# Second pass of a binary convolution block: the kept pairs beside steps 0, 1, 3, 4, 6 and 7 in place of 0 to 5

## The diff under test

The six kept pairs are attached to steps 0, 1, 3, 4, 6 and 7. Half 0 of a kept pair is worked on in its step and half 1 at the start of the next one, on ScalarE and VectorE, and its store is issued in its step's turn on SyncE. Steps 2, 5 and 8 finish a kept pair and start none; steps 3 and 6 start one and finish none. The computation is the same. GpSimd's loads stand as they were; their waits count added parts, which now come at other times.

```diff
+        KEPT_STEP = (0, 1, 3, 4, 6, 7)
+        kept_after = {t + 1: n for n, t in enumerate(KEPT_STEP)}
+        kept_in = {t: n for n, t in enumerate(KEPT_STEP)}
...
-                if t < KEEPS:
-                    if t == 1:
+                if t in kept_in:
+                    n = kept_in[t]
+                    if n == 1:
                         sp.wait_ge(added_kept, parts_before(1) + PARTS // 2)
                         store("kept", 1, out_pairs[2 * kept_index(1) + 1], kept_x(1), 0, HALF)
-                    sp.wait_ge(added_kept, parts_before(t + 1))
-                    store("kept", t, out_pairs[2 * kept_index(t) + 1], kept_x(t), HALF if t < 2 else 0)
+                    sp.wait_ge(added_kept, parts_before(n + 1))
+                    store("kept", n, out_pairs[2 * kept_index(n) + 1], kept_x(n), HALF if n < 2 else 0)
...
@@ ScalarE @@
-                    elif g == 0 and t <= KEEPS:
-                        half_of_kept(t - 1, 1)
-                    elif 0 < t < KEEPS:
-                        half_of_kept(t, 0)
+                    elif g == 0 and t in kept_after:
+                        half_of_kept(kept_after[t], 1)
+                    elif g == 1 and t and t in kept_in:
+                        half_of_kept(kept_in[t], 0)
...
@@ VectorE @@
-                elif t <= KEEPS:
-                    half_of_kept(t - 1, 1)
+                elif t in kept_after:
+                    half_of_kept(kept_after[t], 1)
                 swap_next(t, 1)
                 add_step(t, 1)
-                if 0 < t < KEEPS:
-                    half_of_kept(t, 0)
+                if t and t in kept_in:
+                    half_of_kept(kept_in[t], 0)
```

## The program it belongs to

```python
def _gn(v, G=32, eps=1e-05):            # 64 channels in 32 groups of two
    g = v.reshape(B_, G, C_ // G, H_, W_)
    return ((g - mean(g)) / sqrt(var(g) + eps)).reshape(v.shape)

xa = sign(_gn(x))
wq = sign(wc) * alpha                   # wc: w less its mean over inputs, clipped; alpha = mean |wc|
y  = conv3x3(xa, wq, padding=1) + b
y  = (y - mean(y)) * rsqrt(var(y) + EPS)   # per channel, over the whole batch
y  = y * gamma + beta
return x + relu(y)
```

## Baseline

| | us |
|---|---|
| time before, median of 3 runs | 229.17 (228.0 to 230.21) |
| the profiled execution's own time | 230.1 |
| its span in the profile | 228.3 |
| busy in the span: PE / VectorE / ScalarE | 175.0 / 177.4 / 179.5 |
| second pass, first relu to last add | 136.2 to 224.5 |
| bytes read and written in HBM | 32.41 MB and 25.69 MB |

### Its profile

One profiled execution on the slowest core, in us unless ns is written; L12 is line 12 of the kernel. 1 busy time (PEld: TensorE's weight loads), 2 busy tenths in 40 slices (PEclk: granted clock), 3 DMA queues, 4 the chain that ended last, 5 costly groups with the idle time before them and its releaser, 6 DMA issues.

```text
span 228.3 us, 8171 instructions
## 1 busy us (share of the span) xinstructions
PE 175.0 (77%) x3770; PEld 124.6 (55%) x3770; DVE 177.4 (78%) x314; ACT 179.5 (79%) x123; POOL 2.8 (1%) x10
## 2 busy tenths in 40 slices
PE   0297299898989999899999956764887575687960
PEld 0245156575655867567879634553566354566840
DVE  2752935979889797988976998876897999995743
ACT  2376919989898998989655629999989999977650
POOL 1000000000000000000000000010000000000000
PEclk9999769999999999999999997999599999999996
DMA  5969999999997000000000004679999999999676
GB/s 180 421 255 423 402 405 341 393 372 357 405 348 267 15 3 4 0 6 4 3 3 3 3 0 174 251 225 382 428 413 422 427 424 422 427 429 390 281 299 264
DMA packets 6577, 58.61 MB, mean 257 GB/s; under 512 B 1168, under 2 KB 1168, under 8 KB 2576
## 3 DMA queue, kind: packets, MB, share of 16 engines
q1 hardware_dynamic: 5968, 51.68, 55.8%
q0 software_dynamic: 576, 6.42, 7.5%
HBM read 32.41 MB, written 25.69 MB: 255 GB/s over the span
## 4 chain that ended last, share of the span: by engine, by line
PE 33%; DVE 27%; ACT 24%; DMA 9%; issue 4%; SPq 1%; DVEq 0%
PE ps L556 33%; DMA x_all<-in_x_dram 9%; ACT ps L350 8%; DVE stats_stage L439 8%; ACT signs L268 6%; DVE x_all L516 6%; ACT y_kept L326 5%; DVE stats_stage L434 3%; ACT x_all L288 2%; DVE sums L373 2%; ACT y_kept L293 2%; DVE swapped L396 2%; DVE swapped L395 2%; DVE halves L475 2%; DVE x_all L498 1%
## 5 line engine op out<-in xcount | busy, mean ns | idle before, releaser
L556 PE MATMUL ps<-signs,w_taps 64*64 64x392 bf16 x2592 | 170.1, 335 | 36.2 <-DVE x_all L516 24.1
L556 PEld LDWEIGHTS ps<-signs,w_taps 64*64 64x64 bf16 x2592 | 120.1, 109 | 82.2 <-issue 33.1
L556 PE MATMUL ps<-swapped,w_taps 64*64 64x392 bf16 x1152 | 107.8, 343 | 0.0
L268 ACT ACTIVATE signs<-x_all,neg_total 128x3136 bf16<-128x3136 f32 (+2 forms) x27 | 75.8, 2811 | 12.1 <-PE ps L556 10.3
L556 PEld LDWEIGHTS ps<-swapped,w_taps 64*64 64x64 bf16 x1152 | 63.6, 111 | 2.2 <-issue 2.2
L439 DVE BATCH_NORM_STATS2 stats_stage<-ps 128x6 f32<-128x392 f32 x80 | 39.7, 559 | 4.5 <-PE ps L556 3.9
L350 ACT ACTIVATE ps<-ps,shift,scale 128x784 f32<-128x784 f32 (+1 forms) x30 | 34.9, 1188 | 9.9 <-PE ps L556 8.4
L516 DVE TENSOR_TENSOR x_all<-x_all,ps 128x784 f32<-128x784 f32 (+1 forms) x30 | 36.4, 1242 | 5.7 <-ACT ps L350 5.0
L288 ACT ACTIVATE x_all<-x_all 128x2128 f32<-128x2128 f32 (+2 forms) x16 | 30.4, 1899 | 3.1 <-DMA x_all<-in_x_dram 3.1
L373 DVE TENSOR_REDUCE sums<-x_all 128x1 f32<-128x1008 f32 (+2 forms) x16 | 20.4, 1278 | 5.7 <-DMA x_all<-in_x_dram 5.7
L293 ACT ACTIVATE y_kept<-ps 128x1568 f16<-128x1568 f32 x12 | 17.7, 1472 | 8.5 <-PE ps L556 8.5
(11 more groups left out here) (44 smaller groups left out, 38.5 us busy)
## 6 DMA issues: line engine op xcount, KB each, us to landing
x_all<-in_x_dram SPq DMA_DIRECT2D x15, 1568.0 KB, 9.0
out_dram<-x_all SPq DMA_DIRECT2D x12, 1568.0 KB, 10.4
out_dram<-x_all SPq DMA_DIRECT2D x8, 784.0 KB, 4.6
x_all<-in_x_dram POOLq DMA_DIRECT2D x4, 1568.0 KB, 11.9
x_all<-in_x_dram SPq DMA_DIRECT2D x2, 784.0 KB, 5.5
y_kept<-in_L_conv_w_dram SPq DMA_DIRECT2D x2, 144.0 KB, 3.1
params<-in_L_conv_b_dram SPq DMA_DIRECT2D x2, 0.2 KB, 8.6
params<-in_L_conv_gamma_dram SPq DMA_DIRECT2D x2, 0.2 KB, 8.6
```

What stands on the lines that cost most here:

```text
L268: return nc.scalar.activation(signs[:, j, first + 1:end + 1, 1:W + 1], x_pair[:, first * W:end * W].rearrange("p (h w) -> p h w", w=W), AC ...
L556: return nc.tensor.matmul(ps[col:col + C, bank, 0:CHUNK], w_taps[row:row + C, tap, :], rows, start=(tap == 0), stop=(tap == TAPS * TAPS - 1))
```

## Expected

ScalarE was taken to set the second pass's pace wherever kept pairs are worked on. The step terms summed to about -0.2 us, giving 229.0 us, range 225.5 to 232.5.

## On the chip

Slower: a run takes 2.3% more time than it did.

The changed kernel took 234.46 us (median; 234.09 to 235.37) against 229.63 us for the kernel before: a ratio of 1.0228 with a 95% interval of 1.0163 to 1.0293. It is slower by about 2.3%, outside the forecast range of 225.5 to 232.5 us.

What follows compares the result with a forecast made beforehand.

Steps and rivals of the forecast that it cites:

- ScalarE sets the pace, 9.3 us a step with two kept halves: Second pass, where kept pairs are worked on: ScalarE's chain takes 9.3 us a step, each half costing 1.58 us.
- Nothing moves up to step 3's first relu: Second pass up to 166.26 us: no change, since that relu waits for a convolution at a low granted clock.
- The halves taken out of steps 2 and 3 give about 0: Steps 2 and 3, second pass: removed halves mostly leave ScalarE waiting for PE, about 0; 1.6 us each would give 226 us.
- Step 5 loses a half, 1.6 us: Step 5 of the second pass: one kept half fewer on ScalarE, forecast as -1.6 us.
- Step 6 keeps one half, so no change: Step 6 of the second pass: one kept half before and after, with no time change entered.
- Step 7 gets two halves, 9.3 us in place of about 8: Step 7 of the second pass: two kept halves where it had none, forecast as +1.3 us.
- Step 8 hides its half under PE, 0 to 0.5 us: Step 8 of the second pass: one half but no signs, 5.0 us of ScalarE hidden under PE, 0 to +0.5 us.
- DMA has room at the end: DMA queues in 209-228: 260 and 312 GB/s used, so the last kept store, 1.6 MB or 3.8 us, should fit.
- strongest way to a slower end: End of kernel: the final store queues behind kept stores by one store, 3.8 us, giving 233 us.

## Review

### Why the prediction was wrong

The main cause is that the change interrupts the kept work twice: the second half-slot of steps 2 and 5 and the first of steps 3 and 6 are left empty. Each interruption goes with about half of what was lost. With only one of them left, at either place, the kernel took 232.6 us, by the ratios 1.0 and 1.4% above the kernel before (230.15 us beside these two); with both it took 234.46 against 229.63 us, 2.3% above. In an emptied slot ScalarE does not get on with the next step, since PE is not ready: it waits. So the slot gives back little, while the work it held has to be done later, in steps that had none. With one interruption and three kept halves (4.8 us of ScalarE work) moved into steps 7 and 8, their absence gave 1.4 us in steps 0 to 6 and their presence cost 3.0 us behind; the second interruption cost 2.1 us more. Over the second pass of the changed kernel ScalarE waited for convolutions 11.6 us and not 8.4, and that difference of 3.3 us is nearly the whole growth of 3.4 us, from 88.4 to 91.8.

Point by point:

- **ScalarE sets the pace, 9.3 us a step with two kept halves.** That held: steps 3 to 5 took 9.3 us before.
- **Nothing moves up to step 3's first relu.** It came 0.92 us sooner, by chance: the convolution that it waits for ran at a higher granted clock and took 4.90 us and not 5.81. Step 2 took the same 9.7 us with one kept half, with two, and with one and a useless relu.
- **The halves taken out of steps 2 and 3 give about 0.** Right: with step 2's 0.92 us put down to the clock they gave 0.33 us, in step 3, for 3.2 us of work, and step 4 took back 0.3. ScalarE waited 1.71 and 1.16 us in step 3, against 1.04.
- **Step 5 loses a half, 1.6 us.** It lost 1.42.
- **Step 6 keeps one half, so no change.** This is the step that failed, a term put at nothing: 8.15 us became 10.27. I counted the halves in a step and took its length for a function of that count. Before, the one half of step 6 was the second half of a pair, done while the convolution ran. After, step 6 comes right behind a stop: ScalarE does its relu, has nothing for 2.47 us until PE is ready, and does its half at the end, where the next step needs it to be through.
- **Step 7 gets two halves, 9.3 us in place of about 8.** It went from 8.88 (I had read about 8) to 11.00 us, 2.1 us more where I had 1.3. VectorE stood still for 2.69 us until the first relu behind the stop, PE for 3.98 us behind that; the granted clock fell to 0.50 and the next group took 6.12 us.
- **Step 8 hides its half under PE, 0 to 0.5 us.** Steps 8 and 9 together grew by 1.5 us (13.35 to 14.84). The half was hidden on ScalarE, but its add of 1.79 us stands on VectorE ahead of step 8's second add, and PE's last group waits for that: ScalarE waited 3.08 us for it in place of 1.73. With the halves of step 7 the late halves cost 3.6 us, of which 3.0 are there where ScalarE hardly waited for step 8's first convolution; I had 1.3 to 1.8.
- **DMA has room at the end.** It had: the last store took 3.8 us after the last add in both traces. The "strongest way to a slower end" named the stores and was not what happened, though its size, 233 us, came near; that is luck. The terms as forecast add up to between -0.3 and +0.2 us, and 229.0 stands inside that.

The halved clock, which looks like the culprit in the trace of the changed kernel, is a small part. With PE's idle time filled so that its clock stayed at 1.00 from 204 to 214, the wait of 1.60 us before step 8 went and waits of 3.15 and 2.48 us in step 9 took the place of 1.43 and 3.08; corrected by the 1.08 us that the filling itself cost, about 0.5 us was won, an estimate. With VectorE's kept add moved behind the step's add at the two restarts, the second pass was 0.6 us shorter; the clock did not fall behind the first restart there, and the kernel still took 2.0% longer than before. A fall can cost more than that: in the kernel with the early interruption alone the low clock behind it lasted longer, ScalarE waited 1.46 us and step 4 took 10.85 us and not 9.3. Before these two falls PE had been idle for 3.98 and 3.49 us, and in the kernel before, whose kept work runs on, never for more than 2.84 us from step 3 on; so the falls belong to the interruptions.

That an emptied slot is worth little was shown from both sides. With 6.4 us of useless relu put into the four empty slots the second pass grew by 1.6 us only, 1.4 of them in a step that got none, and the time's ratio to the kernel before was 1.022 (interval 1.014 to 1.031), against 1.023 without them. With the relu and the add of one kept pair left out of the kernel before, 3.2 us of ScalarE work, the time fell by 0.4% (interval 0.992 to 1.0005) and the traced second pass by 1.6 us, of which 0.9 are step 2's clock and 0.7 the work's.

What stays open: the medians lie 4.8 us apart and the profiled runs 4.0, of which 0.6 us come before the second pass. The first relu of that pass stood anywhere from 136.2 to 138.1 us in eight traces whose first pass is the same, so I lay nothing of this on the change. How the cost of an interruption splits into the stop, the restart and the clock behind it was not measured apart. That the kept work ends late is not parted from the first interruption either: both kernels with one interruption end it later than the kernel before, in step 7 and in step 8. Only for the second interruption is the comparison clean, since a kernel with the same late halves, and as many empty slots in one piece, took 232.57 us. Nor do single traces say how often the clock behind a restart stays low for long. In the kernel with PE's idle time filled the last store came 5.4 us after the last add, against 3.7 to 4.0 in the seven others; why is open.

### What to carry to other kernels

When side work is woven into a loop in which engines take turns, its cost is not the sum of its lengths: while it runs without a break, it fills the time in which its engine would wait for the next result. Taking it out of one turn leaves most of that wait, and putting it into a turn that had none costs most of its length (here 3.0 us for 4.8) and delays what stands behind it in each engine's queue. Before moving such work, look in the trace at the turn where it ends already, here 2.48 us of waiting in step 7, and expect that wait again at every new break.

### What the runs showed of the hardware

How long PE had been idle did not by itself tell whether its granted clock would fall, nor when. In the kernel before PE idled for 2.84 us up to 180.43 and the clock stayed at 1.00; in the kernel with the later kept add it idled for 2.13 us, and the clock was 0.50 in 208-210. In the changed kernel it idled for 3.91 us up to 160.99; the clock was 1.00 in 160-162 and 0.58 in 162-164, when PE was at work again. Stretches of 2 us show 0.50 and 1.00 and only values between them where a change falls inside. The Trainium skill, "TensorE: Matmul & The Clock Gate", Part 1, says that the gate knows only the two states, 1.2 and 2.4 GHz; these traces agree, with 6.1 us for a group of matmuls at the one and 3.2 us at the other. What a fall of the clock cost depended on the slack around it. 3 us more of convolution in step 8 of the changed kernel made ScalarE wait 1.60 us, and taking the fall away won about 0.5 us, by the estimate above, since other waits came in its place. With two kept halves in each of the two steps behind, as in the kernel with the early interruption alone, a wait of 1.46 us made step 4 1.55 us longer than the 9.3 us of such a step, and the two steps behind took the same 9.3 us as before. The same program point can also meet either clock: the convolution that PE starts 24.26 us into the second pass took 4.9 us in one trace and 5.8 in another.
